# A megakernel decoder layer: residual loads and output stores issued by SyncE instead of GpSimd, and the mask rows of each score stack loaded behind its halves

## The chip, the cores and the metric

The kernel runs on one core of one Trainium2 chip. The metric is the device time of one execution in microseconds (us). Before the change it is 3115.05 us, the median of three runs (3112.53 to 3115.19). One execution was taken with the hardware profiler.

Engines are named as the profile names them: PE is TensorE (matmuls; PEld its weight loads), DVE VectorE, ACT ScalarE, POOL GpSimd, SP SyncE. SP computes nothing; it issues DMAs in program order, and each wait in that order holds back everything behind it. "Quad" below is a group of four heads, "batch" one of the 16 sequences.

## The reference

A decoder layer on x of 16 sequences x 256 tokens x 512, float32, in three phases:

```
x = x + attn(layernorm(x), w_q, w_kv, w_dense)                  # causal, 16 heads of 128, 4 groups
x = x + xattn(layernorm(x), ctx, mask, mask, Wq, bq, Wk, bk, Wv, bv)
x = x + ffn(layernorm(x), Wg, W1, W2, W3, bias)                 # 8 experts, top 2
```

The change lies in the middle phase. There a sequence is read as 256 channels x 512 positions, with 16 heads of 16 channels:

```
q = Wq @ target + bq;  k = Wk @ source + bk;  v = Wv @ source + bv     # then [16 heads, 16, 512]
dot  = q.T @ k / sqrt(16)
mask = target_mask[:, None] * source_mask[None, :]
dot  = mask * dot - (1 - mask) * 1e6
out  = (softmax(dot) * mask) @ v.T
```

## The kernel before

The three phases run one after the other. The first (lines 35 to 670) takes the trace to about 1413 us, the cross attention (`cross_attention_phase`, line 673) from there to 2485.5 us, the experts the rest.

In the cross attention each batch has four quads. For a quad, the scores of its four heads are single matmuls against a `stack`: 64 partitions for each half of the quad (`i` = 0, 1), holding three copies of 16 rows of split projections (high and low parts of q and k), 8 "aux" rows made from the mask, and, in the last two of these, the negative row maxima. PE makes the scores of every quad twice. "M" fills (`max_scores`, line 1515) feed the row maximum on DVE (`maximum`, line 1389); two quads later "E" fills (`exp_scores`, line 1527) feed the exponential on ACT (`exps`, line 1264), and `values_product` (line 1538) multiplies by v. One batch is 16 turns (4 quads x 4 blocks of 128 positions), and in quad q of batch b the M fills belong to quad q+2, so in the third quad of a batch they begin on quad 0 of the next batch. Before the first M of a quad PE waits for `stacked[quad]`, which all eight DMAs of that stack must have raised (line 1519). Between the turns PE also makes the projections of the next batch.

The stack is filled by SP:

- `stack_half(b, q, i)` (line 943): three DMAs of 128 KB, SBUF to SBUF, from `tile` (b_split) or, for quad 3, from its copy `late`.
- `stack_aux(b, q)` (line 953): two DMAs of 64 KB from DRAM (mask_rows_split), 8 rows each, one for each half.
- `stack_negmax(b, q)` (line 971): the maxima of quad q, after ACT has copied them (`nm_rows_done`).

The rest of SP's order, written out by hand in `body` (lines 1016 to 1079), brings inputs, masks and `late`, moves sums of exponentials out and their reciprocals through DRAM and back into `r_b` (`sums_out`, `reciprocals_out`, `reciprocals_in`). Four waits on `e_filled` in a batch let a quad's rows be overwritten once PE has made its E fills. The wait on `tile_low` (line 1047) is for POOL's last step on the next batch's q and k (`tile_low_part`, line 1119, the instruction at line 1111).

POOL finishes the output: `residual` (line 1149) multiplies o by the reciprocals (line 1152) and adds the residual `x_res` into `y` (line 1158). `store_y` (line 1145) writes y of a batch in four DMAs of 128 KB, `load_res` (line 1141) reads the next x_res in four more. In the kernel before POOL issues these eight itself, once a batch, after the last `residual` of the batch before (lines 1190 to 1192).

Of the kernel before, what the change touches and what calls it, by code (L numbers as in the profile page):

```python
# [12 lines left out]
F32 = mybir.dt.float32  # L13
# [659 lines left out]
def cross_attention_phase(nc, x1_seq, context_seq, mask, mask_cols, w_qT, b_q, w_kT, b_k, w_vT, b_v, aux_dram, rinv_dram, x2_seq):  # L673
# [10 lines left out]
    DH = 16  # L684
# [16 lines left out]
    with ExitStack() as ctx:  # L701
# [209 lines left out]
        with nc.Block() as block:  # L911
            @block.sync
            def _(sp):
# [38 lines left out]

                def stack_aux(b, q):

                    for i in range(2):
                        r = SIDE * i + AUX
                        sp.dma_start(stack[r:r + AUXROWS, q].bitcast(F32), aux_dram[b]).then_inc(stacked[q], 16)

                def stack_quad(b, q):

                    stack_aux(b, q)
                    for i in range(2):
                        stack_half(b, q, i)
# [25 lines left out]
                def reciprocals_in(g, q):  # L989
                    wait_alone(sp, r_stored, 16 * (g + 1), (consts, 4))  # L990
                    wait_alone(sp, y_done, g + 1, (consts, 4))
                    sp.dma_start(r_b[:, q, :], rinv_dram[q].rearrange("(j o t) -> j o t", j=HQ, o=1)
                                 .to_broadcast([HQ, 32, T])).then_inc(r_loaded[q], 16)

# [19 lines left out]
                stack_negmax(0, 0)  # L1014

                def body(b, first, tail, last):
# [3 lines left out]
                    stack_aux(b, 3)  # L1020
# [21 lines left out]
                    if not last:  # L1042
                        wait_alone(sp, e_filled, UNITS * (g + 1), (consts, 4))
                        stack_aux(b + 1, 0)
                    stack_negmax(b, 2)
                    if not last:
                        wait_alone(sp, tile_low, 4 * (b + 2), (consts, 4))
                        stack_half(b + 1, 0, 0)
# [9 lines left out]
                    if not last:  # L1058
                        wait_alone(sp, e_filled, UNITS * (g + 2), (consts, 4))
                        stack_aux(b + 1, 1)  # L1060
                        stack_half(b + 1, 1, 0)
# [5 lines left out]
                    reciprocals_in(g, 0)  # L1067

                    if not last:
                        wait_alone(sp, e_filled, UNITS * (g + 3), (consts, 4))  # L1070
                        stack_aux(b + 1, 2)
                        stack_half(b + 1, 2, 0)
# [10 lines left out]
                for back in (2, 1):  # L1083
                    reciprocals_out(QUADS * B - back, QUADS - back)
                    reciprocals_in(QUADS * B - back, QUADS - back)
                sp.wait_ge(y_stored, 16 * HQ * B)

            @block.gpsimd
            def _(pool):
# [47 lines left out]
                def rows(seq, b, j):  # L1137

                    return seq[b].rearrange("(q j d) t -> j d q t", q=QUADS, j=HQ)[j]

                def load_res(b):
                    for j in range(HQ):
                        nc.gpsimd.dma_start(x_res[32 * j:32 * j + DH, :, :], rows(x1_seq, b, j)).then_inc(xres_loaded, 16)

                def store_y(b):
                    for j in range(HQ):
                        nc.gpsimd.dma_start(rows(x2_seq, b, j), y[32 * j:32 * j + DH, :, :]).then_inc(y_stored, 16)

# [13 lines left out]
                pool.sem_inc(y_done, QUADS)  # L1162
# [7 lines left out]
                pool.wait_ge(xres_clear, 1)  # L1170
                load_res(0)
# [6 lines left out]
                def body(b, first, tail, last):  # L1178
# [9 lines left out]
                    if not first:  # L1188
                        residual(b - 1, g - 1, 3)
                        wait_alone(pool, y_done, g + QUADS, (consts, 5))  # L1190
                        store_y(b - 1)
                        load_res(b)
# [17 lines left out]
                pool.wait_ge(y_done, QUADS * B + QUADS)  # L1210
                store_y(B - 1)
# [1107 lines left out]
```

## Time and profile before

| what | value |
|---|---|
| median of 3 runs | 3115.05 us |
| the profiled execution | 3115.19 us, its span 3113.6 us |
| busy over the whole span | PE 2689.0 us (86%), DVE 1919.4 (62%), ACT 1348.5 (43%), POOL 1013.4 (33%) |
| mean granted PE clock | 0.93 |
| queue q1 (SP's DMAs) | 114016 packets, 201.88 MB, 29.8% of 16 engines' span |
| queue q0 (POOL's DMAs) | 22128 packets, 54.43 MB, 9.0% |

Shares of busy time average phases with different limits. In a timeline row the numbers are the start and the length; where an engine sat idle before the instruction, brackets say how long and who released it. For an instruction of SP, or of POOL's DMA issue, the length is the time of issuing it, not that of the transfer. The tool's granted clock is 1.00 at 2.4 GHz and 0.50 at 1.2 GHz.

### The profile page before, as it was taken

Reading aid. Unit: us, or ns where it says so; the run is one execution under the profiler, and the core shown is the slowest. Engines: PE = TensorE matmul, PEld = TensorE weight load, DVE = VectorE, ACT = ScalarE, POOL = GpSimd, SP = SyncE. Lnnn points to the kernel's source line nnn. Section 1 sums busy time; section 2 is a strip of 40 time slices with the busy share of each in tenths; the row PEclk is TensorE's granted clock in tenths of the full one; section 3 lists DMA queues with packets and bytes.
Section 4 is the critical chain, followed back from the end, with each engine's and each line's share of the span. In section 5 each row is a group of like instructions: output and inputs, shape, how many; then the busy total and the mean of one; then the engine's idle time right before and its main releaser. Section 6 shows DMA issues by size and latency. Waiting matters only on the chain. (4 is left out here: it accounts for less than half of the span.)

```text
span 3113.6 us, 49696 instructions
## 1 busy us (share of the span) xinstructions
PE 2689.0 (86%) x15042; PEld 1824.7 (59%) x15043; DVE 1919.4 (62%) x3963; ACT 1348.5 (43%) x2725; POOL 1013.4 (33%) x1157
## 2 busy tenths in 40 slices
PE   7999999999999999983888888888888434399997
PEld 6888888888888888862333333333333122166664
DVE  6555555666555555545887778787777278344443
ACT  4333334444343333331666766676666322122221
POOL 1111111222111111123344554555454346422222
PEclk9999999999999999995898999999999666699999
DMA  3111001121111110015677777776776254455554
GB/s 109 41 40 40 33 12 36 40 82 68 41 41 40 40 40 32 10 55 94 92 126 130 129 126 122 133 124 123 125 134 103 61 217 153 156 95 95 98 96 76
DMA packets 140431, 265.49 MB, mean 85 GB/s; under 512 B 39104, under 2 KB 42048, under 8 KB 138832
## 3 DMA queue, kind: packets, MB, share of 16 engines
q1 hardware_dynamic: 114016, 201.88, 29.8%
q0 software_dynamic: 22128, 54.43, 9.0%
q10 hardware_dynamic: 4224, 8.39, 0.7%
q8 instruction: 34, 0.56, 0.1%
q14 instruction: 29, 0.24, 0.0%
HBM read 139.43 MB, written 64.90 MB: 66 GB/s over the span
## 5 line engine op out<-in xcount | busy, mean ns | idle before, releaser
L1389 DVE TENSOR_REDUCE b_negmax<-b_ps_s 128x2 f32<-128x1024 f32 x512 | 618.2, 1221 | 175.5 <-PE b_ps_s L1523 170.0
L1264 ACT ACTIVATE b_probs<-b_ps_s 128x1024 f32<-128x1024 f32 x512 | 516.9, 1021 | 251.3 <-PE b_ps_s L1534 249.5
L255 POOL TENSOR_SCALAR probs<-probs,rinv 128x256 f32<-128x256 f32 x256 | 242.1, 946 | 1099.8 <-DVE rinv L407 1099.8
L1523 PE MATMUL b_ps_s<-b_stack 54*128 54x512 f32 x1024 | 235.7, 457 | 106.8 <-DMA b_stack<-b_split 52.6
L289 ACT ACTIVATE probs<-ps_s,negmax 128x128 f32<-128x128 f32 x256 | 94.2, 368 | 478.5 <-DVE negmax L400 478.5
L1545 PE MATMUL b_ps_o<-b_probs,b_v_stack 128*32 128x512 f32 x2048 | 294.6, 649 | 5.2 <-ACT b_probs L1264 5.2
L1534 PEld LDWEIGHTS b_ps_s<-b_stack 56*128 56x128 f32 x1024 | 99.4, 191 | 330.8 <-issue 177.2
L1534 PE MATMUL b_ps_s<-b_stack 56*128 56x512 f32 x1024 | 259.3, 505 | 34.7 <-DVE b_negmax L1389 17.3
L511 PE MATMUL ps_proj<-xT_h,wq_h 128*128 128x512 f32 x512 | 215.8, 422 | 0.0
L2124 POOL DMA_INDIRECT out<-e_y,e_place_int x71 | 110.5, 1556 | 304.1 <-DMA out<-e_y,e_place_int 261.7
L1523 PEld LDWEIGHTS b_ps_s<-b_stack 54*128 54x128 f32 x1024 | 104.9, 201 | 164.5 <-ACT b_probs L1264 78.3
L511 PE MATMUL ps_proj<-xT_h,wq_l 128*128 128x512 f32 x512 | 201.2, 393 | 0.0
L511 PE MATMUL ps_proj<-xT_l,wq_h 128*128 128x512 f32 x512 | 199.9, 390 | 0.0
L2163 DVE TENSOR_TENSOR e_xT_l<-e_ps_x,e_xT_h 128x512 fp32r<-128x512 f32 x71 | 49.1, 691 | 232.5 <-ACT e_xT_h L2139 232.5
L1152 POOL TENSOR_TENSOR b_out_tiles<-b_o_sb,b_out_tiles 128x512 f32<-128x512 f32 x64 | 82.4, 1288 | 333.4 <-DMA b_out_tiles<-row_sum_inverses 333.4
L511 PE MATMUL ps_s<-kT_h,qT_h 128*128 128x128 f32 (+1 forms) x512 | 164.7, 322 | 0.0
L511 PE MATMUL ps_d<-wd_h,cT_h 128*128 128x512 f32 x384 | 157.6, 410 | 1.4 <-DVE cT_l L356 1.4
L407 DVE RECIPROCAL rinv<-rowsum 128x2 f32<-128x2 f32 x256 | 42.2, 165 | 179.2 <-ACT probs L291 179.1
L511 PE MATMUL ps_d<-wd_h,cT_l 128*128 128x512 f32 x384 | 150.5, 392 | 0.0
L511 PE MATMUL ps_d<-wd_l,cT_h 128*128 128x512 f32 x384 | 150.0, 391 | 0.0
L511 PE MATMUL ps_s<-kT_l,qT_h 128*128 128x128 f32 (+1 forms) x512 | 142.7, 279 | 0.0
L356 DVE TENSOR_TENSOR pT_l<-ps_pT,pT_h 128x384 fp32r<-128x384 f32 x256 | 140.5, 549 | 2.6 <-ACT pT_h L284 2.6
(269 smaller groups left out, 6786.4 us busy)
## 6 DMA issues: line engine op xcount, KB each, us to landing
b_stack<-b_split SPq DMA_DIRECT2D x288, 128.0 KB
e_row<-rows_by_expert SPq DMA_DIRECT2D x71, 258.0 KB, 2.6
x_in<-in_x SPq DMA_DIRECT2D x16, 1024.0 KB, 7.5
x<-acc SPq DMA_DIRECT2D x16, 1024.0 KB, 5.0
b_out_tiles<-row_sum_inverses SPq DMA_DIRECT2D x64, 256.0 KB
b_stack<-b_late SPq DMA_DIRECT2D x96, 128.0 KB
acc<-in_x SPq DMA_DIRECT2D x8, 1024.0 KB, 5.9
acc<-x SPq DMA_DIRECT2D x8, 1024.0 KB, 5.6
```

Source lines behind the costliest of these rows:

```text
L255: nc.gpsimd.tensor_scalar(probs[:, s, P:3 * P], probs[:, s, P:3 * P], rinv[:, s, 1:2], None, ALU.mult).then_inc(probs_done, 1)
L289: nc.scalar.activation(probs[:, s, 0:P], ps_s[s][:, 0:P], ACT.Exp, bias=negmax[:, s, 0:1], accum_out=rowsum[:, s, 0:1])
L356: return nc.vector.tensor_tensor(dst, ps, h.bitcast(F32), ALU.subtract)
L511: ins = nc.tensor.matmul(out, w[a][w_at], m[b][m_at], start=st, stop=en)
L1152: nc.gpsimd.tensor_tensor(r_b[:, q, :], o_sb[:, q, :], r_b[:, q, :], ALU.mult).then_inc(o_scaled, 1)
L1264: nc.scalar.activation(probs[:, k % 2, p, :, :], ps[:], ACT.Exp, scale=0.25).then_inc(e_done, 1)
L1389: nc.vector.tensor_reduce(negmax[:, k, p, :], ps[:], AX.X, ALU.max, negate=True).then_inc(m_reduced, 1)
L1523: ins = nc.tensor.matmul(ps[:, i, :], stack[rows, quad, 0, p, k * P:(k + 1) * P], stack[rows, quad, 1, p, :], start=True, stop=True)
L1534: ins = nc.tensor.matmul(ps[:, i, :], stack[rows, q, 1, p, k * P:(k + 1) * P], stack[rows, q, 0, p, :], start=True, stop=True)
L1545: ins = nc.tensor.matmul(ps_o[32 * h:32 * h + 32, :], v_stack[:, k, HQ * q + h, :], probs[:, k % 2, h // 2, h % 2, :], start=(k == 0), sto ...
L2124: nc.gpsimd.indirect_dma_start(out, bass.IndirectOffsetOnAxis(place_int[i][:], 0), y[i][:], None, compute_op=ALU.add).then_inc(y_out, 16)
L2163: nc.vector.tensor_tensor(xT[1][:], ps_x[i][:], xT[0][:].bitcast(F32), ALU.subtract).then_inc(x_low, 1)
```

## The change

1. `stack_aux` is gone. Each `stack_half` issues the aux DMA of its own half, after its three copies. So an aux DMA no longer goes out ahead of the half it belongs to, but behind it.
2. For quad 0 of the next batch the wait on `tile_low` and the first half move ahead of `stack_negmax(b, 2)`.
3. `load_res` and `store_y` move from POOL to SP, with the same DMAs. In the loop they stand behind `reciprocals_in(g, 0)`, with a wait for the last `residual` of the batch before; the first load stands behind the prologue's `stack_negmax(0, 0)`, the last store at the end of SP's program.
4. `reciprocals_in` no longer waits on `y_done`, and `y_done` loses its head start of four.

```
@@ SP
                 def stack_half(b, q, i):
...
                         sp.dma_start(stack[r:r + DH, q, :, :, :].bitcast(F32),
                                      of[src, query:key + 1:key - query].bitcast(F32)).then_inc(stacked[q], 16)
-
-                def stack_aux(b, q):
-
-                    for i in range(2):
-                        r = SIDE * i + AUX
-                        sp.dma_start(stack[r:r + AUXROWS, q].bitcast(F32), aux_dram[b]).then_inc(stacked[q], 16)
+                    r = SIDE * i + AUX
+                    sp.dma_start(stack[r:r + AUXROWS, q].bitcast(F32), aux_dram[b]).then_inc(stacked[q], 16)
...
                 def reciprocals_in(g, q):
                     wait_alone(sp, r_stored, 16 * (g + 1), (consts, 4))
-                    wait_alone(sp, y_done, g + 1, (consts, 4))
...
                 stack_negmax(0, 0)
+                sp.wait_ge(xres_clear, 1)
+                load_res(0)
...
                     if not last:
+                        wait_alone(sp, tile_low, 4 * (b + 2), (consts, 4))
                         wait_alone(sp, e_filled, UNITS * (g + 1), (consts, 4))
-                        stack_aux(b + 1, 0)
+                        stack_half(b + 1, 0, 0)
                     stack_negmax(b, 2)
-                    if not last:
-                        wait_alone(sp, tile_low, 4 * (b + 2), (consts, 4))
-                        stack_half(b + 1, 0, 0)
                     sums_out(g, 0)
...
                     reciprocals_in(g, 0)
+                    if not first:
+                        wait_alone(sp, y_done, g, (consts, 4))
+                        store_y(b - 1)
+                        load_res(b)
 
                     if not last:
                         wait_alone(sp, e_filled, UNITS * (g + 3), (consts, 4))
-                        stack_aux(b + 1, 2)
                         stack_half(b + 1, 2, 0)
@@ POOL
-                pool.sem_inc(y_done, QUADS)
...
-                pool.wait_ge(xres_clear, 1)
-                load_res(0)
...
                     if not first:
                         residual(b - 1, g - 1, 3)
-                        wait_alone(pool, y_done, g + QUADS, (consts, 5))
-                        store_y(b - 1)
-                        load_res(b)
```

Two places of SP's order are spoken of below. The first, in the loop, is ahead of quad 0 of the next batch (b_split is `tile`, mask_rows_split the aux rows, b_nm_rows the maxima, b_o_sb the sums). Before:

```order
L930 DMA b_mask_r<-in_mask 128x1x16
L30 ISA
L957 ISA
L957 DMA b_stack<-mask_rows_split 8x2048 x2
L30 REGISTER_ALU
L975 DMA b_stack<-b_nm_rows 2x2x512 x2
L30 REGISTER_ALU
L950 DMA b_stack<-b_split 16x2x1024 x3
L983 DMA b_sums<-b_o_sb 128x1x16
L950 DMA b_stack<-b_split 16x2x1024 x3
```

Now, with what each waits for:

```order
L930 DMA b_mask_r<-in_mask 128x1x16
L30 REGISTER_ALU
L30 ISA [waits b_tile_low,b_consts]
L950 DMA b_stack<-b_split 16x2x1024 [waits b_e_filled,b_consts]
L950 DMA b_stack<-b_split 16x2x1024 x2
L953 ISA
L953 DMA b_stack<-mask_rows_split 8x2048
L30 REGISTER_ALU
L970 DMA b_stack<-b_nm_rows 2x2x512 [waits b_nm_rows_done,b_consts]
L970 DMA b_stack<-b_nm_rows 2x2x512
L978 DMA b_sums<-b_o_sb 128x1x16 [waits b_consts,b_r_done,b_o_out]
L950 DMA b_stack<-b_split 16x2x1024 x3
```

The first half went ahead of the maxima; an aux DMA stands behind each half (that of the second half is the next row). The second place is SP's order between quad 1's stack and the first half of quad 2's. Before:

```order
L950 DMA b_stack<-b_split 16x2x1024 x3
L30 REGISTER_ALU
L992 DMA b_out_tiles<-row_sum_inverses 128x1x512
L30 REGISTER_ALU
L957 DMA b_stack<-mask_rows_split 8x2048 x2
L950 DMA b_stack<-b_split 16x2x1024 x3
```

Now; four rows like the one at L999 and four like the one at L995 stand there, of which the last of the one and the first of the other are in this piece:

```order
L999 DMA out<-b_out_tiles 16x4x512
L995 ISA
L995 DMA b_out_tiles<-x1 16x4x512
L995 ISA
L995 DMA b_out_tiles<-x1 16x4x512
L995 ISA
L995 DMA b_out_tiles<-x1 16x4x512
L995 ISA
L995 DMA b_out_tiles<-x1 16x4x512
L30 REGISTER_ALU
L950 DMA b_stack<-b_split 16x2x1024 [waits b_e_filled,b_consts]
L950 DMA b_stack<-b_split 16x2x1024 x2
```

The eight DMAs that left POOL stand in one row ahead of quad 2's stack.

## Rows read from the trace of the kernel before

**Rows 1.** Stretches: busy us per engine (instructions), granted clock, DMA share, GB/s.

```profile
1461.30:2374.60 913.30, 790.22 (x4670) 320.97 (x4670) 722.34 (x858) 595.78 (x697) 452.91 (x587) 0.92 0.72 122
...
1950.00:1959.00 9.00, 9.00 (x68) 4.56 (x65) 7.06 (x7) 5.18 (x6) 5.29 (x8) 1.00 0.76 108
```

**Rows 2.** PE's waits from 1461.3 to 2374.6: total us, times, longest.

```profile
PE b_ps_s L1523 <- DMA b_stack<-b_split: 50.5, 15, 11.4
```

**Rows 3.** Timeline of PE in batch 8: start, length, instruction, idle before it.

```profile
1941.26 0.49 PE L1534 MATMUL b_ps_s<-b_stack 56*128 56x512 f32 x2 [0.88 <-ACT b_probs L1264]
1944.59 0.79 PE L1523 MATMUL b_ps_s<-b_stack 54*128 54x512 f32 x2 [2.84 <-DMA b_stack<-b_split]
```

**Rows 4.** Stretches from one such wait's end to the next.

```profile
1944.60:2005.30 60.70, 53.03 (x320) 21.61 (x320) 48.03 (x58) 41.05 (x48) 32.28 (x42) 0.95 0.73 128
2005.30:2068.00 62.70, 54.77 (x322) 22.11 (x322) 48.09 (x58) 41.06 (x48) 32.31 (x42) 0.91 0.73 124
```

**Rows 5.** Timeline of SP ahead of quad 0's stack, batch 8.

```profile
1931.32 0.65 SPq L930 DMA_DIRECT2D b_mask_r<-in_mask  x1
1932.31 0.69 SPq L957 DMA_DIRECT2D b_stack<-mask_rows_split  x2
1933.18 1.42 SPq L975 DMA_DIRECT2D b_stack<-b_nm_rows  x2
1934.78 1.96 SPq L950 DMA_DIRECT2D b_stack<-b_split  x3
1936.89 1.07 SPq L983 DMA_DIRECT2D b_sums<-b_o_sb  x1
1938.00 2.60 SPq L950 DMA_DIRECT2D b_stack<-b_split  x3
```

**Rows 6.** Timeline of POOL there.

```profile
1932.67 1.28 POOL L1111 TENSOR_TENSOR b_split<-b_raw_q,b_split 128x512 fp32r<-128x512 f32 x1 [0.65 <-ACT b_split L1251]
```

**Rows 7.** DMA of 1936 to 1944: packets, MB, share of 16 engines.

```profile
q1 hardware_dynamic: 432, 1.02, 101.3%
```

**Rows 8.** Timeline of the last batch: a second half and the matmul that waited.

```profile
2397.79 1.93 SPq L950 DMA_DIRECT2D b_stack<-b_split  x3
...
2403.70 0.19 PEld L1523 LDWEIGHTS b_ps_s<-b_stack 54*128 54x128 f32 x2 [0.41 <-DMA b_stack<-b_split]
```

**Rows 9.** Timelines of SP and POOL around the second place, batch 8.

```profile
1953.64 1.30 POOL L1158 TENSOR_TENSOR b_out_tiles<-b_out_tiles 128x512 f32<-128x512 f32 x1
1955.74 0.59 SPq L992 DMA_DIRECT2D b_out_tiles<-row_sum_inverses  x1
1958.32 2.37 POOL L1143 DMA_DIRECT2D b_out_tiles<-x  x4
1959.66 1.72 SPq L957 DMA_DIRECT2D b_stack<-mask_rows_split  x2
```

**Rows 10.** Quad 2's second half and its first M: batches 7, 8 and 9.

```profile
1906.99 1.96 SPq L950 DMA_DIRECT2D b_stack<-b_split  x3
1913.23 0.40 PE L1523 MATMUL b_ps_s<-b_stack 54*128 54x512 f32 x2
...
1967.52 1.97 SPq L950 DMA_DIRECT2D b_stack<-b_split  x3
1974.38 0.40 PE L1523 MATMUL b_ps_s<-b_stack 54*128 54x512 f32 x2
...
2029.19 1.96 SPq L950 DMA_DIRECT2D b_stack<-b_split  x3
2036.92 0.39 PE L1523 MATMUL b_ps_s<-b_stack 54*128 54x512 f32 x2
```

**Rows 11.** DMA of 1957.5 to 1965: packets, MB, share of 16 engines.

```profile
q0 software_dynamic: 370, 1.02, 65.6%
q1 hardware_dynamic: 210, 0.52, 29.4%
```

**Rows 12.** Timelines of the prologue: POOL's first loads, PE's first M.

```profile
1448.50 2.36 POOL L1143 DMA_DIRECT2D b_out_tiles<-x  x4 [0.33 <-POOL b_out_tiles L1169]
...
1461.31 1.22 PE L1523 MATMUL b_ps_s<-b_stack 54*128 54x512 f32 x4 [11.45 <-DMA b_stack<-b_split]
```

More of the change, by code:

```diff
@@ L951, in stack_half @@
                                      of[src, query:key + 1:key - query].bitcast(F32)).then_inc(stacked[q], 16)
-                def stack_aux(b, q):
-                    for i in range(2):
-                        r = SIDE * i + AUX
-                        sp.dma_start(stack[r:r + AUXROWS, q].bitcast(F32), aux_dram[b]).then_inc(stacked[q], 16)
+                    r = SIDE * i + AUX
+                    sp.dma_start(stack[r:r + AUXROWS, q].bitcast(F32), aux_dram[b]).then_inc(stacked[q], 16)
                 def stack_quad(b, q):
-                    stack_aux(b, q)
                     for i in range(2):
@@ L990, in reciprocals_in, with rows, load_res, store_y @@
                     wait_alone(sp, r_stored, 16 * (g + 1), (consts, 4))
-                    wait_alone(sp, y_done, g + 1, (consts, 4))
                     sp.dma_start(r_b[:, q, :], rinv_dram[q].rearrange("(j o t) -> j o t", j=HQ, o=1)
                                  .to_broadcast([HQ, 32, T])).then_inc(r_loaded[q], 16)
+                def rows(seq, b, j):
+                    return seq[b].rearrange("(q j d) t -> j d q t", q=QUADS, j=HQ)[j]
+                def load_res(b):
+                    for j in range(HQ):
+                        sp.dma_start(x_res[32 * j:32 * j + DH, :, :], rows(x1_seq, b, j)).then_inc(xres_loaded, 16)
+                def store_y(b):
+                    for j in range(HQ):
+                        sp.dma_start(rows(x2_seq, b, j), y[32 * j:32 * j + DH, :, :]).then_inc(y_stored, 16)
                 load_xc(0)
@@ L1019, in body @@
                         wait_alone(sp, e_filled, UNITS * g, (consts, 4))
-                    stack_aux(b, 3)
                     wait_alone(sp, late_copied, 16 * (b + 1), (consts, 4))
@@ L1059, in body @@
                         wait_alone(sp, e_filled, UNITS * (g + 2), (consts, 4))
-                        stack_aux(b + 1, 1)
                         stack_half(b + 1, 1, 0)
@@ L1085, in _ @@
                     reciprocals_in(QUADS * B - back, QUADS - back)
+                sp.wait_ge(y_done, QUADS * B)
+                store_y(B - 1)
                 sp.wait_ge(y_stored, 16 * HQ * B)
@@ L1135, in values @@
                     ins.then_inc(v_done, 1)
[L1137 to L1147, printed above, removed]
                 def residual(b, g, q):
@@ L1209, in _ @@
                 residual(B - 1, QUADS * B - 1, 3)
-                pool.wait_ge(y_done, QUADS * B + QUADS)
-                store_y(B - 1)
             @block.scalar
```

## The prediction

> **What bounds the kernel now.** I first read the busy shares by stretch. The change touches only the cross attention. In its steady part, 913 us long [rows 1], PE is busy 790 us, DVE 722, ACT 596, POOL 453, and the DMA engines 0.72 of the time. PE comes closest to being the bound, but it is not always busy, so the next view is what PE waits for. Only one item there is a DMA: 50.5 us in 15 waits, all before a matmul of line 1523 [rows 2], the M fills. One of these waits is the prologue's 11.45 us [rows 12]; that leaves 39.05 us in 14 waits, 2.8 us each, one per batch. A fifteenth, in the last batch, falls just outside the stretch, so I reckon with 15.
>
> The timeline shows which one it is. In batch 8 PE starts an E fill at 1941.26 and then stands 2.84 us until 1944.59, when the first M of the next batch's quad 0 finds its stack complete [rows 3]. From 1950 to 1959 PE is busy for 9.00 of 9.00 us [rows 1]. So when this wait ends later, nothing on PE makes the time good: each extra us lengthens the batch by about one. SP's order ahead of this stack is the place to price first. Second comes the stack of quad 2, which does not stall PE now, and I ask how close it is.
>
> The clock has a part too. From one such wait's end to the next takes 60.7 us at a mean granted clock of 0.95 and 62.7 us at 0.91 [rows 4], with PE's matmuls of 0.79 us right behind the wait [rows 3] where the same shape takes 0.50 elsewhere. The time at 1.2 GHz follows the idle time of PE, and more of it cost 2.0 us in a batch.
>
> **Part 1: SP's order ahead of quad 0's stack.** Before: two aux DMAs at 1932.31 (0.69 us), the maxima (1.42), the first half (1.96), the sums (1.07), the second half from 1938.00 (2.60) [rows 5]. PE is released at 1944.59, 6.6 us after the second half's first issue. A second half that meets no backlog takes 5.9 us from issue to release: 2397.79 to 2403.70 [rows 8]. The 0.7 us between is backlog: from 1936 to 1944 the DMA engines are full (101.3%) for 1.02 MB [rows 7], about 1.0 us per 128 KB.
>
> Now: SP is free at 1931.97 but waits for POOL's last `tile_low_part`, which ends at 1933.95 [rows 6]. The first half starts at about 1934.05, 0.7 us earlier than 1934.78. Then come 1.96 for it, 0.35 for one aux (half of 0.69), 1.42 for the maxima, 1.07 for the sums and some 0.5 of gaps: the second half starts at 1939.35, 1.35 us later than before. From there 5.9 us to the end of its three copies give 1945.25, and its aux DMA, now last, adds 0.35 (its issue) to 0.6 (64 KB at the rate of [rows 7] is 0.5). That is 1945.6 to 1945.85, or +1.0 to +1.3 us.
>
> The other bound takes the transfers as the limit. They start 0.7 us earlier, but two aux DMAs that ran in idle time before (1932.3 to 1934.8) now stand among the copies: 128 KB, 1.0 us, if both count, 0.5 if the second runs beside the last copy. That gives +0.3 or -0.2 us. The later of the two bounds decides, since both the issue and the transfer must be done. I take +1.1, and keep -0.2 to +1.3. Times 15: **+16.5 us** (-3 to +19.5).
>
> The maxima of quad 2 now go out behind the first half, at about 1936.5 to 1938. At 1.0 us per 128 KB the half and its aux are through by about 1939.5. The E fill that needs the maxima starts at 1941.26 [rows 3], and even if it were late, PE would stand until 1944.59 or more anyway. I take nothing; without that cover it would be about 1 us a batch.
>
> **Part 2: eight DMAs more on SP ahead of quad 2's stack.** In batch 8 SP ends `reciprocals_in` at 1956.33 and stands until 1959.66 for PE's E fills [rows 9]. The eight new DMAs go here. POOL issues four such in 2.37 us [rows 9], SP three of 16 partitions in 1.96 [rows 5]: 0.6 to 0.65 each, 4.8 to 5.2 us in all, of which 3.3 are covered. The new wait on `y_done` is for a POOL instruction that ends at 1954.94, 1.4 us before SP comes; free as long as neither moves by more. So quad 2's first half starts at 1961.5 instead of behind aux DMAs that take 1.72 here. The half ends at 1961.5 + 1.96 + 0.35 = 1963.8, where it ended at 1959.66 + 1.72 + 0.05 + 1.96 = 1963.4. Its second half goes out 0.4 to 0.5 us later, and its aux DMA adds 0.35 to 0.6: the stack is ready about 1.0 us later.
>
> How much room is there? Second half's issue plus 5.9, against the first M [rows 10]: 1912.9 against 1913.23 (0.3 us), 1973.4 against 1974.38 (1.0), 2035.1 against 2036.92 (1.8). So a delay of 1.0 gives a new wait of 0.7, 0 and 0, some 0.3 on average: **+4.5 us** over 15. Bounds: 0 if the issues hide, and 1.0 a batch, +15, if the 1.4 us ahead of `y_done` is used up.
>
> A rule of the Trainium skill bears on this. In the trace POOL's queue moves its 1.02 MB at 65.6% of the engines while SP's gets 29.4% beside it [rows 11]. The skill (DMA: Bandwidth & Descriptors, Queues, rings and completion order) says that each DMA engine takes turns between the queues that have work; the two rows are such sharing. Put on one queue, the megabyte would go ahead of the stack instead of beside it, and by the rule the stack's first copies would start behind it. From the row, 65.6% of 7.5 us is 4.9 us of engines for the megabyte; issued from 1956.4, with 2.9 us of latency (5.9 less three copies at 1.0), it is through by about 1964.2, while the second half goes out at 1968. The rule changes who goes first and not this sum.
>
> **Part 3: POOL.** It loses about 4.9 us of issuing a batch (2 x 2.37 and gaps [rows 9]) at a mean load of 453 in 913 us [rows 1]. PE's waits name no POOL instruction, so this is worth 0; what follows on POOL (the next context's low part, `residual`) comes a few us earlier, into idle time.
>
> **Part 4: the prologue.** POOL's first loads, 512 KB from 1448.50, run while PE waits 11.45 us for quad 0's stack [rows 12]. They now go out behind the prologue's stacks. At 4.9 us a megabyte that frees up to 2.5 us: **-2.5 us**, once (0 to -2.5). The last store changes its issuer and nothing else, 0. The wait dropped from `reciprocals_in` was for work four quads back, 0.
>
> **The clock.** A wait 40% longer may hold the 1.2 GHz longer. If two more of the batches go from 60.7 to 62.7 us [rows 4], it is **+4 us** (0 to +18, if the nine or so short batches all do).
>
> **The sum.** 16.5 + 4.5 - 2.5 + 4 = 22.5 us. The profiled execution took 3115.19 us (span 3113.6), the median is 3115.05, so its own time serves: 3137.7, say **3138 us**. By the parts' bounds the forecast case runs from 3115 to 3165.
>
> **The rivals.**
>
> - *SP becomes the bound.* Place: the eight DMAs and the `y_done` wait ahead of quad 2's stack. POOL's `residual` waits for reciprocals that come through SP's own queue, behind the late copy and both halves, so each delay of part 1 moves `y_done` too. If it comes 1.5 us or more behind SP, the 5.2 us of issues start later, and quad 2 stalls in every batch, by about 2 us, with a second stretch of 1.2 GHz at 1 to 2 us. 15 x (1.1 + 2 + 1) = 60: 3175 us. Against it: 1.4 us of margin and 3.3 of cover [rows 9].
> - *It is hidden.* The transfers, not the issues, end last at quad 0 (backlog of 0.7 us [rows 5, 8] speaks for it), so +0.3 at most, and quad 2's room takes the rest: 15 x 0.2 - 2.5 = 0 or 1 us, 3115 us.
> - *Faster.* Quad 0's first half starts 0.7 us earlier and the sums and maxima are issued faster than their 1.07 and 1.42. PE's wait falls by 0.2 to 0.5 us and some 62.7 us batches become 60.7: -15 x 0.35 - 3 x 2 - 2.5 = -14 us, 3101. It decides if the second half goes out before 1938.0, or if backlog alone fixes its end. Against it: between the first half and the second stand 2.8 us of other issues now, where 1.07 stood.
> - *The change does not do what it says.* SP's order shows the eight DMAs and the moved half, so I leave no chance for this.
>
> Another rule speaks for "no price": the Trainium skill (DMA: Bandwidth & Descriptors, Issuing engines are not separate DMA queues) says that the choice of the issuing engine only matters for the time of initiating, usually small beside the transfer. Here that time is 5.2 us [rows 5, 9] against 3.3 of cover, so the trace agrees on what moves but not that it is small; by the rule alone part 2 would be 0 and the sum 3133.
>
> **How the numbers follow.** Forecast case 0.53, SP the bound 0.17, hidden 0.17, faster 0.13. A measurement tells about 0.2% (6.2 us) from no change. Slower is the forecast case and the first rival, 0.70; same 0.17; faster 0.13. The range goes from 3105, which takes in "hidden" and a part of "faster", to 3175, the middle of "SP the bound".
>
> **What would show it.** Part 1: PE's wait before the first M of quad 0 at about 3.9 us instead of 2.8, with SP's second half about 5.2 us behind the end of POOL's low part. Part 2: eight issues on SP of 0.6 us each, no visible wait for `y_done`, and small new waits for quad 2 in the batches with least room. Part 4: 11.45 down to about 9. The forecast is wrong if quad 0's wait stays at 2.8 or falls, if the time at 1.2 GHz changes much more than by two batches, or if other waits of PE, for ACT or DVE, shrink by what these grow.

## The result, and the profile of the changed kernel

| | kernel before | changed kernel |
|---|---|---|
| median of the runs made with it, us | 3115.01 (4 runs) | 3213.03 (4 runs, 3204.22 to 3221.28) |
| ratio, 95% interval | 1 | 1.029 (1.0262 to 1.032) |
| profiled execution, us (span) | 3115.19 (3113.6) | 3204.09 (3202.3) |
| mean granted clock over the span | 0.930 | 0.918 |

The changed kernel is 2.9% slower. The forecast was 3138 us, with a range up to 3175: the direction held, the size did not, and the result lies outside the range. The ratio rests on all 22 recorded executions of the changed kernel (3186.10 to 3221.28 us), of which the four in the table are among the slower; their medians alone lie 98 us apart, 3.1%. The two profiled executions differ by 88.9 us, 2.85%, so they can be compared with each other.

From the page of the changed kernel, the lines that the change touches: busy time of each engine, the DMA queues (packets, MB, share of 16 engines), and two groups (busy us, mean ns of one, then idle time ahead of them and what ended most of it).

```profile
PE 2722.2 (85%) x15042; PEld 1833.2 (57%) x15043; DVE 1922.2 (60%) x3963; ACT 1350.6 (42%) x2725; POOL 946.8 (30%) x1029
...
q1 hardware_dynamic: 124256, 218.66, 32.4%
q0 software_dynamic: 15984, 37.64, 6.1%
...
L1513 PE MATMUL b_ps_s<-b_stack 54*128 54x512 f32 x1024 | 244.5, 475 | 169.2 <-DMA b_stack<-mask_rows_split 115.3
...
L1150 POOL TENSOR_TENSOR b_out_tiles<-b_o_sb,b_out_tiles 128x512 f32<-128x512 f32 x64 | 82.6, 1291 | 412.4 <-DMA b_out_tiles<-row_sum_inverses 412.1
```

L1513 is the M fill, line 1523 before. What it waits for has become longer, and has changed its name: the last DMA into the stack is now an aux copy. L1150 is `residual`; the reciprocals that it waits for end its wait, but PE does not wait for it.

**Where the time went.** I take the steady part, from the first M of quad 0 in batch 1 to that of batch 15, 14 periods. The columns are the stretch, its length, then busy us and count for PE, PEld, DVE, ACT, POOL, then the granted clock, the DMA share and GB/s. First the changed kernel: the whole part, and two periods of it.

```profile
1511.00:2465.80 954.80, 781.20 (x4482) 310.92 (x4482) 679.56 (x808) 578.38 (x672) 389.64 (x470) 0.89 0.68 111
1918.90:1988.40 69.50, 56.51 (x320) 22.29 (x320) 48.25 (x58) 41.24 (x48) 28.10 (x34) 0.87 0.68 111
1988.40:2055.80 67.40, 55.13 (x322) 21.98 (x322) 48.78 (x58) 41.36 (x48) 28.14 (x34) 0.91 0.70 115
```

And the same part of the kernel before:

```profile
1511.80:2374.60 862.80, 750.57 (x4480) 304.02 (x4480) 677.77 (x808) 574.74 (x672) 444.30 (x577) 0.93 0.72 123
```

The part grew by 92.0 us (954.8 - 862.8), which is all of it: the prologue ends 0.8 us earlier and the rest behind batch 15 is some 2.5 us shorter. PE is busy 30.6 us longer with the same matmuls (4482 against 4480), at a clock of 0.89 against 0.93. The other 61.4 us are idle time of PE. DVE and ACT do the same work in the same time (within 4 us). POOL has 55 us less to do and nothing is gained by it.

What PE waits for, between 1500 and 2460 us (us in total, times, longest), of the changed kernel:

```profile
PE b_ps_s L1513 <- DMA b_stack<-mask_rows_split: 101.0, 27, 4.7
PE b_ps_s L1513 <- ACT b_probs L1254: 44.1, 85, 0.7
PE b_ps_s L1524 <- DVE b_negmax L1379: 15.2, 16, 1.7
PE b_ps_s L1524 <- DMA b_stack<-b_nm_rows: 10.2, 9, 1.4
```

and the one row of before, over the same window, that the first answers to (as [rows 2] without the prologue):

```profile
PE b_ps_s L1523 <- DMA b_stack<-b_split: 41.1, 15, 2.9
```

Waits for a stack went from 15 to 27, and from 41 to 101 us. Quad by quad, ahead of the first M: quad 0's wait was 2.74 us in the mean of 15 batches and is 4.53; quad 2's was 0 in all 15 and is 2.74, in 14 of them. Over 14 periods that is 25 + 38 = 63 us, against 61.4 us of new idle time. So the account is: 25 us at quad 0, 38 at quad 2, and 31 us by which the same matmuls took longer at the lower granted clock.

**One batch of SP's queue.** The timeline of the changed kernel around batch 8 (start, us, engine, line, operation, count, and in brackets the idle time before it and what ended it; SPq is SP's queue of DMA issues). L950 is `stack_half`, L953 its aux copy, L970 the maxima, L978 the sums, L986 and L982 the reciprocals in and out, L999 the stores, L995 the loads.

```profile
1974.45 1.28 POOL L1121 TENSOR_TENSOR b_split<-b_raw_q,b_split 128x512 fp32r<-128x512 f32 x1 [0.66 <-ACT b_split L1241]
1975.95 1.98 SPq L950 DMA_DIRECT2D b_stack<-b_split  x3
1978.13 1.02 SPq L953 DMA_DIRECT2D b_stack<-mask_rows_split  x1
1979.34 1.39 SPq L970 DMA_DIRECT2D b_stack<-b_nm_rows  x2
1980.90 0.59 SPq L978 DMA_DIRECT2D b_sums<-b_o_sb  x1
1981.53 1.92 SPq L950 DMA_DIRECT2D b_stack<-b_split  x3
...
1988.44 0.80 PE L1513 MATMUL b_ps_s<-b_stack 54*128 54x512 f32 x2 [4.62 <-DMA b_stack<-mask_rows_split]
...
1999.70 1.14 SPq L986 DMA_DIRECT2D b_out_tiles<-row_sum_inverses  x1
2001.12 2.86 SPq L999 DMA_DIRECT2D out<-b_out_tiles  x4
2004.20 3.12 SPq L995 DMA_DIRECT2D b_out_tiles<-x  x4
2007.50 2.07 SPq L950 DMA_DIRECT2D b_stack<-b_split  x3
2009.68 1.14 SPq L953 DMA_DIRECT2D b_stack<-mask_rows_split  x1
2010.91 1.17 SPq L982 DMA_DIRECT2D row_sum_inverses<-b_r_out  x1
2012.26 1.40 SPq L970 DMA_DIRECT2D b_stack<-b_nm_rows  x2
2014.46 1.94 SPq L950 DMA_DIRECT2D b_stack<-b_split  x3
...
2021.45 0.50 PE L1513 MATMUL b_ps_s<-b_stack 54*128 54x512 f32 x2 [2.64 <-DMA b_stack<-mask_rows_split]
```

*Quad 0.* From the end of `tile_low` (1975.73) to the second half's issue are 5.8 us, and 6.9 more to the release of PE: 12.7, where before they were 10.6 (1933.95 to 1944.59 [rows 3, 6]). *Quad 2.* From quad 0's first M to the issue of quad 2's second half were 22.9 us (1944.59 to 1967.52 [rows 3, 10]) and are 26.0 now; then come 7.0 us to the release of PE, where the prediction reckoned 5.9 [rows 8] and 0.35 to 0.6 for the aux.

One kind of row stands out: an aux copy now takes SP 1.0 us. Over the whole run, minimum, median and maximum in ns, of the changed kernel

```profile
L953 SPq DMA_DIRECT2D b_stack<-mask_rows_split x128: 806/1018/1855, 1449.1 to 2507.6; - x128
```

and of the kernel before:

```profile
L957 SPq DMA_DIRECT2D b_stack<-mask_rows_split x128: 277/290/1929, 1446.5 to 2402.3; - x128
```

It is the same DMA, of the same bytes, 128 times. What differs is the place: behind three stack copies instead of ahead of them.

### The profile page after: what moved, and what is told of

It reads as the page before. It is cut to its first block and busy times, and to the rows that moved or that the text cites. A ratio compares the mean times of both kernels' runs of the same rounds, so it can differ in the third digit from the quotient of the medians.

```text
span 3202.3 us, 49614 instructions
## 1 busy us (share of the span) xinstructions
PE 2722.2 (85%) x15042; PEld 1833.2 (57%) x15043; DVE 1922.2 (60%) x3963; ACT 1350.6 (42%) x2725; POOL 946.8 (30%) x1029
## 5 line engine op out<-in xcount | busy, mean ns | idle before, releaser
L1513 PE MATMUL b_ps_s<-b_stack 54*128 54x512 f32 x1024 | 244.5, 475 | 169.2 <-DMA b_stack<-mask_rows_split 115.3
L1535 PE MATMUL b_ps_o<-b_probs,b_v_stack 128*32 128x512 f32 x2048 | 306.2, 673 | 6.8 <-ACT b_probs L1254 6.8
L1524 PEld LDWEIGHTS b_ps_s<-b_stack 56*128 56x128 f32 x1024 | 101.3, 195 | 339.9 <-issue 172.7
L1513 PEld LDWEIGHTS b_ps_s<-b_stack 54*128 54x128 f32 x1024 | 109.1, 209 | 230.1 <-issue 118.7
L1150 POOL TENSOR_TENSOR b_out_tiles<-b_o_sb,b_out_tiles 128x512 f32<-128x512 f32 x64 | 82.6, 1291 | 412.4 <-DMA b_out_tiles<-row_sum_inverses 412.1
```

The costliest lines, as they stand in the source:

```text
L1150: nc.gpsimd.tensor_tensor(r_b[:, q, :], o_sb[:, q, :], r_b[:, q, :], ALU.mult).then_inc(o_scaled, 1)
L1513: ins = nc.tensor.matmul(ps[:, i, :], stack[rows, quad, 0, p, k * P:(k + 1) * P], stack[rows, quad, 1, p, :], start=True, stop=True)
L1524: ins = nc.tensor.matmul(ps[:, i, :], stack[rows, q, 1, p, k * P:(k + 1) * P], stack[rows, q, 0, p, :], start=True, stop=True)
L1535: ins = nc.tensor.matmul(ps_o[32 * h:32 * h + 32, :], v_stack[:, k, HQ * q + h, :], probs[:, k % 2, h // 2, h % 2, :], start=(k == 0), sto ...
```

## The experiments

The change has three parts that can be had one by one: **aux** (the aux copy behind each half), **io** (loads and stores issued by SP instead of POOL) and **order** (quad 0's first half ahead of quad 2's maxima). The first six experiments are the kernels with one or two of the parts; with the kernel before and the changed one they make a full table. The kernel before varied a little between executions (3109.7 to 3133.8 us), so I compare ratios, each with the kernel before as it was timed beside that experiment.

**Each part alone.** *aux*, in the kernel before:

```
 def stack_half(b, q, i):
     ... three copies ...
+    r = SIDE * i + AUX
+    sp.dma_start(stack[r:r + AUXROWS, q].bitcast(F32), aux_dram[b]).then_inc(stacked[q], 16)
-def stack_aux(b, q): ...            # and its five calls
```

> The kernel before with one part of the change: each half's aux DMA issued behind its three copies instead of ahead of both halves. The changed kernel is 98 us slower; its trace shows PE waiting 4.3 to 4.7 us for quad 0's stack (2.8 before) and 2.3 to 3.4 us for quad 2's (none before), and an aux DMA issued right behind three copies takes SP about 1.1 us instead of 0.35. Theory A (the aux order costs most): about 1.1 us of issue between the halves and 1 us at the end of the stack, so quad 0 waits about 2 us longer and quad 2 about 1 us: 15 x 3 = 45 us, with the time at 1.2 GHz up to 60; 3160 to 3175. Theory B (the eight DMAs on SP cost most; the aux DMAs are short and hide): at most +10, 3115 to 3125.

Measured: 3142.42 us, ratio 1.0061 (1.0041 to 1.0081). Neither theory's range has it: the aux order alone costs less than half of what A said.

*io*, in the kernel before: `rows`, `load_res` and `store_y` go from POOL to SP with `sp.dma_start`, the first load and the last store stand as in the changed kernel, and into SP's body goes:

```
     reciprocals_in(g, 0)
+    if not first:
+        wait_alone(sp, y_done, g + QUADS, (consts, 4))
+        store_y(b - 1)
+        load_res(b)
```

> The kernel before with another part: the residual loads and the stores of y issued by SP at the changed kernel's place, aux DMAs ahead of the halves. Theory A: eight issues take about 6.2 us where 3.3 to 4.7 are covered, quad 2's stack has 0.3 to 1.8 us of room: a wait of about 1 us there, quad 0 as before: +15 to +25, 3130 to 3140. Theory B: quad 2 waits about 3 us a batch as in the changed kernel, with a second stretch of 1.2 GHz: +60 to +75, 3175 to 3190.

Measured: 3144.41 us, ratio 1.0063 (1.0027 to 1.0099), as theory A has it.

*order*, in the kernel before:

```
     wait_alone(sp, e_filled, UNITS * (g + 1), (consts, 4))
     stack_aux(b + 1, 0)
-stack_negmax(b, 2)
-if not last:
-    wait_alone(sp, tile_low, 4 * (b + 2), (consts, 4))
     stack_half(b + 1, 0, 0)
+stack_negmax(b, 2)
```

(with the `tile_low` wait put ahead of the one on `e_filled`).

> The kernel before with the third part alone: the wait for tile_low, both aux DMAs and the first half of quad 0 ahead of the maxima; stores and loads on POOL. The second half then starts about 1.2 us later, behind half, maxima and sums. Theory C (each part delays a stack, and only what is beyond its room is waited for; quad 0 has no room): PE's wait for quad 0 goes from 2.7 to 3.8 us as in the kernel that also had the stores and loads on SP, quad 2 waits for nothing: +15 to +20, 3130 to 3140. Rival: the earlier start of the transfers makes up for it, and the 16 us between the kernels with and without this order came from its meeting with the stores: +0 to +5.

Measured: 3139.25 us, ratio 1.0054 (1.0035 to 1.0074).

**Two parts together**, each the changed kernel with one part taken back (the wait for `y_done` ahead of the reciprocals in stands in these as before the change). Without *aux* (the two aux copies again ahead of the halves):

> The changed kernel with one part undone: the two aux DMAs of a quad again ahead of its halves (behind the waits for tile_low and e_filled); stores and loads on SP and the first half of quad 0 ahead of the maxima stay, and so does the old wait in reciprocals_in, which held nobody. Theory A: nearly all goes back; quad 0's wait about 3 us, quad 2's 1 us: 3130 to 3145. Theory B: 3180 to 3200, quad 2's wait stays at 3 us.

Measured: 3155.35 us, ratio 1.0117 (1.0086 to 1.0147): above A's range and far below B's.

Without *io* (loads and stores again on POOL):

> The changed kernel with the other part undone: stores and loads on POOL again; aux DMAs behind their halves and the first half of quad 0 ahead of the maxima stay. Theory A: quad 0's wait stays at 4.6 us and quad 2's is about 0.5: 3155 to 3175. Theory B: 3115 to 3135.

Measured: 3170.15 us, ratio 1.0148 (1.0123 to 1.0172).

Without *order*:

```
-    wait_alone(sp, tile_low, 4 * (b + 2), (consts, 4))
     wait_alone(sp, e_filled, UNITS * (g + 1), (consts, 4))
-    stack_half(b + 1, 0, 0)
 stack_negmax(b, 2)
+if not last:
+    wait_alone(sp, tile_low, 4 * (b + 2), (consts, 4))
+    stack_half(b + 1, 0, 0)
```

> The changed kernel with the third part undone: aux DMAs behind their halves and stores and loads on SP, but the maxima ahead of quad 0's first half as before. Alone the two parts cost 19 and 20 us. Additive: 3155. Theory C: quad 2's room (0.3 to 1.8 us, 1 on average) is used up once and not twice, so quad 2's wait is 0.2 + 0.8 + 1, about 2 us, quad 0's 3.4: 39 + 15 and some time at 1.2 GHz, 3170 to 3190.

Measured: 3192.69 us, ratio 1.0219 (1.0202 to 1.0236).

The whole table, with the mean wait of PE ahead of the first M of quad 0 and of quad 2 (15 batches of the profiled execution, counted from the timeline), the mean period, and the time at 1.2 GHz in the 14 periods, the sum of the stretches in which the trace has the granted clock at 0.50:

| parts | ratio | quad 0, us | quad 2, us | period, us | at 1.2 GHz, us |
|---|---|---|---|---|---|
| none (before) | 1 | 2.74 | 0 | 61.6 | 118 |
| aux | 1.0061 | 3.44 | 0.23 | 62.9 | 109 |
| io | 1.0063 | 2.72 | 0.84 | 64.6 | 160 |
| order | 1.0054 | 3.79 | 0 | 63.0 | 131 |
| io + order | 1.0117 | 3.78 | 1.31 | 64.3 | 129 |
| aux + order | 1.0148 | 4.61 | 0.26 | 64.6 | 133 |
| aux + io | 1.0219 | 3.45 | 2.59 | 66.7 | 194 |
| all (changed) | 1.029 | 4.53 | 2.74 | 68.2 | 214 |

Three things follow. At quad 0 the effects add: order is worth +1.05 us, aux +0.70, both +1.87, and io nothing. At quad 2 they do not: aux alone gives 0.23 us and io alone 0.84, but both 2.59. And in the time, *io + order* is the sum of its parts (1.17% against 0.63 + 0.54), though at quad 2 it waits 1.31 us, more than its parts, while *aux + io* is not (2.19% against 0.61 + 0.63). The surplus sits where aux and io meet, at quad 2. Its stack had room: second half's issue plus 5.9, as in [rows 10], gives 0.0 to 1.9 us before the first M in batches 2 to 15, 1.1 in the mean. Each part alone is mostly paid out of that room, but both draw on the same room, and it can be spent once. The order part, added to aux + io, brings 0.7%, about what it brings alone.

The two parts act at different steps of quad 2's stack. Counted from quad 0's first M and in the mean of 15 batches, its second half goes out at 23.0 us before and with *aux*, at 24.9 with *io* and at 25.4 with both. Where quad 2 waits, PE is released 6.0 us behind that issue in *io*, and 7.0 to 7.1 in *aux* and *aux + io*, whose aux copy stands behind it. So *aux* delays the stack by 1.1 us, *io* by 1.9, and both by 3.4. Delays of 1.1 and 1.9 less one room of 1.1 are 1.9 us of wait; 2.59 were measured. Most of the rest is that with both the second half leaves another 0.5 us later, and that PE gets to the place 0.4 us sooner.

PE's waits by line in three of them (the same window as above) show how the stack's row grows. Of *aux*,

```profile
PE b_ps_s L1514 <- DMA b_stack<-mask_rows_split: 56.7, 25, 3.8
```

of *io*,

```profile
PE b_ps_s L1524 <- DMA b_stack<-b_split: 53.4, 22, 2.8
```

of *aux + io*:

```profile
PE b_ps_s L1515 <- DMA b_stack<-mask_rows_split: 86.2, 28, 3.7
```

**Is it the issuing or the bytes?** The eight DMAs of *io* move 1 MB. The kernel before keeps its loads and stores on POOL here, and SP issues eight further DMAs at the same place. Each has 16 partitions x 4 runs of 16 bytes, which is 1 KB and not the 4 KB that the expectation names. (SP also waits for the eight of the batch before, which are long through.)

```
+def load_small(b):
+    for n in range(2):
+        for j in range(HQ):
+            sp.dma_start(small[32 * j:32 * j + DH, n, :, :],
+                         x1_seq[b].rearrange(...)[j][:, :, 0:4]).then_inc(small_in, 16)
...
     reciprocals_in(g, 0)
+    load_small(b)
```

> The kernel before, with eight DMAs more on SP at the changed kernel's place (behind the first reciprocals_in of a batch) that carry 4 KB each, 16 partitions x 4 runs of 16 bytes, into a tile nobody reads; stores and loads stay on POOL. It splits SP's issue time from the megabyte's turn in SP's queue. If the issues cost: as with the stores and loads on SP, quad 2 waits about 0.8 us and the time is +15 to +25, 3130 to 3140. If the bytes in the one queue cost: 3115 to 3120, no wait for quad 2.

Measured: 3172.82 us, ratio 1.0152 (1.0128 to 1.0176). That is above both ranges. In batch 8 the eight took SP 6.92 us (6.5 in the mean of 15 batches):

```profile
1984.31 6.92 SPq L1002 DMA_DIRECT2D b_small<-x  x8
```

The row of all 128 (KB each, median us to landing):

```profile
b_small<-x SPq DMA_DIRECT2D x128, 1.0 KB, 4.8
```

The eight of *io* took 6.0 there, from the start of the first row to the end of the second:

```profile
1968.06 2.85 SPq L1005 DMA_DIRECT2D out<-b_out_tiles  x4
1971.20 2.89 SPq L1001 DMA_DIRECT2D b_out_tiles<-x  x4
```

Quad 0's wait stayed at 2.73 us and quad 2's came to 1.86, in 13 of 15 batches. That is more than under *io*, with 1/128 of the bytes. So the price is SP's time of issue, and the megabyte as such is not needed for it. (What the megabyte does in SP's queue beyond that is not shown: in this kernel POOL's megabyte still runs beside the stack.) Not all of the 1.5% is these waits: the span grew by 59 us, of which the 14 periods have 41, the time up to batch 1 has 5.5 and the time behind batch 15 has 13, for which I have no cause.

**Does quad 0's stack set the pace the other way too?** If the end of this stack decides, a faster stack must win time. Six copies of 128 KB fill it, three that read the 16 partitions of one head and then three that read those of the next. Here quad 0's six go out in one go, the two sources in turn, where the first half stood:

```
+def stack_both(b, q):
+    for n, (query, key) in enumerate(PAIRS):
+        for i in range(2):
+            ... the copy (i, n) as in stack_half ...
...
-stack_half(b + 1, 0, 0)
+stack_both(b + 1, 0)
 sums_out(g, 0)
-stack_half(b + 1, 0, 1)
```

> The kernel before, with quad 0's six stack copies issued in one go at the first half's place and the two halves in turn, so that two copies next to each other read other partitions and write other partitions. Theory P: three copies in a row that read the same 16 partitions hold each other up (packets of 4096 bytes take 0.6 us there, some 0.16 where few are in flight), so alternating makes the stack ready sooner than the 9.7 us it takes now from the first issue; 6 or less would take PE's wait of 2.7 us away: 3060 to 3090. Theory Q: the 16 DMA engines are the limit whatever the order; ready after 8.5 to 9.5 us, a wait of 2 to 2.7 us: 3105 to 3120.

Measured: 3089.56 us, ratio 0.9896 (0.988 to 0.9913). Theory P's time holds, though quad 0 still waits about 1 us.

```profile
1917.27 3.99 SPq L961 DMA_DIRECT2D b_stack<-b_split  x6
...
1925.34 0.75 PE L1533 MATMUL b_ps_s<-b_stack 54*128 54x512 f32 x2 [1.08 <-DMA b_stack<-b_split]
```

From the first copy's issue to PE's release 8.07 us, before 9.81 (1934.78 to 1944.59 [rows 3, 5]). Two things were changed at once, so its control has the six in one go but not in turn (the two loops swapped):

> Control for the kernel with alternating halves (35 us faster than before): quad 0's six copies issued in one go at the same place, but first the three of one half, then the three of the other. Theory P (neighbouring copies that read the same partitions hold each other up): the gain is in the alternation, so PE's wait for quad 0 stays at 2.2 to 2.8 us; 3105 to 3120. Rival R (the gain came from the second half going out at 1936.8 instead of 1938, with the sums behind it): wait about 1 us and 3085 to 3095, as with alternation.

Measured: 3109.75 us over 10 runs, ratio 0.998 (0.9961 to 0.9998).

```profile
1932.20 5.25 SPq L961 DMA_DIRECT2D b_stack<-b_split  x6
...
1941.37 0.79 PE L1533 MATMUL b_ps_s<-b_stack 54*128 54x512 f32 x2 [2.19 <-DMA b_stack<-b_split]
```

9.17 us. Taking them in one go gives 0.2%, taking them in turn 0.8%. A third kernel leaves SP's order and all destinations as they were and only changes which partitions are read, in all four quads (its output is therefore not the reference's):

```
 for n, (query, key) in enumerate(PAIRS):
-    src = slice(base + DH * i, base + DH * (i + 1))        # ahead of the loop before
+    part = (i + n) % 2
+    src = slice(base + DH * part, base + DH * (part + 1))
```

> The kernel before with its order and its destinations, but in every half the three copies read from the two groups of 16 partitions in turn (first, second, first) instead of the same one three times. The stacks then hold the wrong heads' rows in part, so the output is not the reference's; the bytes, descriptors and waits are the same. If reading the same partitions holds the copies up: each half is through sooner, quad 0's wait is 1 to 2 us less than 2.7, 3080 to 3100. If it is the writing side or the DMA engines themselves: no change, 3110 to 3120.

Measured: 3094.03 us, ratio 0.9926 (0.9899 to 0.9952).

```profile
1929.42 1.95 SPq L951 DMA_DIRECT2D b_stack<-b_split  x3
...
1932.20 1.87 SPq L951 DMA_DIRECT2D b_stack<-b_split  x3
...
1937.62 0.50 PE L1524 MATMUL b_ps_s<-b_stack 54*128 54x512 f32 x2 [1.19 <-DMA b_stack<-b_split]
```

8.20 us, and the second half takes SP 1.87 us instead of 2.60 [rows 5]. So it is the reading: copies in a row that read the same 16 partitions hold one another up. The packets say so directly. Between the first copy's issue and PE's release the trace has 192 packets of 4096 bytes, and one took 0.60 us in the mean of batches 2 to 14 of the kernel before, 0.53 in one go, 0.38 in turn, and 0.39 where only the reading was changed. So the engines that the prediction found full at 101.3% [rows 7] were full of slow packets.

**The changed kernel with all its stacks in turn.** All quads use `stack_both`, with the two aux copies behind it:

> The changed kernel (stores and loads on SP, first stack, then maxima) with all quads' six copies in one go, the halves in turn, and both aux DMAs behind them. Theory C with P: the change cost what it did because its delays of 1 to 3 us met stacks without room. With a stack through about 2 us sooner and only one aux tail, quad 0's wait falls from 4.5 to 2 to 3 us and quad 2's from 2.7 to 0 to 1: most of the 98 us comes back, 3110 to 3150. Rival: SP's issue time alone is the limit in the changed kernel, so the copies' order does not matter: 3180 or more.

Measured: 3119.72 us over 10 runs, ratio 1.0003 (0.9983 to 1.0022). The waits ahead of the M fills are gone for quads 0 and 2, and with them the whole 2.9%. (Copies in turn, in one go, and the aux copies moved behind all six: in this kernel these three were not tried apart.) What is left is a wait of the E fill for the maxima, which now stand behind six copies and two aux:

```profile
PE b_ps_s L1531 <- DMA b_stack<-b_nm_rows: 71.6, 26, 5.3
```

**A better version.** The alternating six of quad 0 in the kernel before, and ahead of the maxima as the change has it:

```
     wait_alone(sp, e_filled, UNITS * (g + 1), (consts, 4))
     stack_aux(b + 1, 0)
-stack_negmax(b, 2)
...
+    stack_both(b + 1, 0)
+stack_negmax(b, 2)
 sums_out(g, 0)
```

> The kernel with quad 0's alternating copies and the changed kernel's order on top: the six copies (behind the aux DMAs and the wait for tile_low) ahead of the maxima. Nothing stands between the halves any more, so the earlier start by up to 0.7 us is a gain and not, as in the kernel before, a delay of the second half: quad 0's wait falls from 1.0 to about 0.3 us, 3070 to 3085. Rival: the maxima, now 4 us later, come late for quad 2's exponentials and take it back: 3090 to 3110, with a wait for b_nm_rows before line 1534's matmul.

Measured: 3080.74 us, ratio 0.9874 (0.9849 to 0.9899). Its median is the lowest of this study, but the interval overlaps that of the alternating six alone (0.988 to 0.9913), so what the order adds is not shown. Quad 0's M waits for nothing; the matmul ahead of it waits for the maxima instead. M fills still wait for their stack 12 times, nine of them at quad 2:

```profile
PE b_ps_s L1543 <- DMA b_stack<-b_nm_rows: 26.5, 17, 2.3
PE b_ps_s L1532 <- DMA b_stack<-b_split: 11.2, 12, 1.9
```

Most of the gain is clock. Over the 14 periods, 828.2 us instead of 862.8,

```profile
1513.20:2341.40 828.20, 724.64 (x4482) 297.74 (x4480) 696.26 (x812) 574.18 (x672) 444.77 (x578) 0.98 0.71 128
```

PE's idle time fell by 8.6 us and its busy time, for the same matmuls, by 26; the time at 1.2 GHz went from 118 to 37 us.

## Why the prediction was wrong

It named the right two places and the right resource, and mis-sized what stood there.

**What bounds the kernel: held.** An extra us of wait for quad 0's stack lengthened the batch by about one or a little more. *order* added 1.05 x 15 = 16 us of wait and cost 0.54%, 17 us; *aux* added 0.93 x 15 = 14 us and cost 19; the alternating copies took away 1.80 us at quad 0 and added 0.17 at quad 2, 24 us in all, and gave 32.

**Part 1, quad 0: right mechanism, term too small.** +1.1 us a batch was forecast, +1.8 came: 27 us instead of 16.5. The two steps in batch 8: from `tile_low` to the second half's issue 5.8 us instead of 5.4, since the aux took 1.02 instead of 0.35 (in turn the sums fell from 1.07 to 0.59), and from there to PE 6.9 us instead of 6.25 to 6.5, as the aux behind the second half costs again: 1.0 us where 0.35 to 0.6 were put (at quad 2, PE was released 7.0 us behind the second half's issue with it and 6.0 without). The order of the halves and maxima alone is worth +1.05, nearly all that I gave to the two; the aux comes on top with +0.7. The maxima were forecast to cost nothing. The E fill does wait 10.2 us for them in 9 waits, but right ahead of the longer wait for the stack, which covers this, as said.

**Part 2, quad 2: the step that failed.** The stack was forecast about 1.0 us late against 0.3 to 1.8 us of room, so 0.3 us a batch or +4.5 us. It came 2.74 us beyond the room: +41 us over 15 batches, and outside the bound of +15. The steps, relative to quad 0's first M, in batch 8:

| | forecast | measured |
|---|---|---|
| the eight DMAs start | 11.8 | 12.7 |
| they take SP, with gaps | 5.1 | 6.4 |
| quad 2's first half starts | 16.9 | 19.1 |
| from there to its second half | 6.5 | 7.0 |
| from there to PE | 6.25 to 6.5 | 7.0 |

No line is far off. The steps are late by 0.9, 1.3, 0.5 and 0.5 or more, together 3.2 us, on top of the 1.0 us that was reckoned with. The room had 1.0 us in this batch, which leaves 3.2; PE's own work up to there took 0.6 us longer, and 2.64 us were seen. A forecast of a difference between a delay and a small room takes the whole error of the delay, and my bounds (0 to 1.0 us a batch) did not carry those errors on. (Nor were the bounds added up rightly: by the parts they give 3110 to 3168, not 3115 to 3165. The result lies outside either.) The cause is the same in all: what I took as the price of an issue was its price elsewhere. The aux went in at 0.35 us, half of a pair that goes out ahead of everything. The row for a DMA behind a half stood in [rows 5], the sums at 1.07; in the changed kernel the sums take 0.59 at their new place, and the aux 1.02. The reciprocals in went in at 0.59 [rows 9] and take 1.14, now that they follow a half's aux. And POOL's four in 2.37 us [rows 9] were no measure for SP's, which take 2.86 and 3.12.

**The rule that spoke for "no price".** *io* alone cost 0.63%, and eight DMAs of 1 KB, which move next to nothing, 1.52%. The trace thus speaks against leaving the time of initiating out of the sum when the issuing queue stands ahead of a tight stack. The Trainium skill (DMA: Bandwidth & Descriptors, Issuing engines are not separate DMA queues) calls that time usually small; by it part 2 would have been 0, and here part 2 was the largest term, and *io* alone delayed its stack by 1.9 us. The other rule that the prediction took from the Trainium skill, on queues that take turns (DMA: Bandwidth & Descriptors, Queues, rings and completion order), changed no term, and the runs do not separate it: quad 2 waited longer with 8 KB more in front of it on SP's queue (1.86 us) than with the megabyte there (0.84).

**Part 3, POOL, and the `y_done` wait: held.** POOL's lighter load brought nothing. SP waited for `y_done` once in the whole run, 7.1 us, ahead of the last stores.

**Part 4, the prologue: right sign, washed out.** Quad 0's wait there fell from 11.45 to 6.15 us, more than the 2.5 forecast, and its first M came 3.5 us earlier, at 1457.8 against 1461.31. By batch 1 only 0.8 us of it were left.

**The clock: right sign, far too small.** +4 us was forecast, for two more batches like the slower ones of [rows 4]. The time at 1.2 GHz went from 118 to 214 us, and PE's busy time for the same matmuls rose by 30.6 us. The kernels that wait at quad 2 have most of it (small DMAs 146, *io* 160, *aux + io* 194, all 214 us), and *order* and *aux + order*, with their wait nearly all at quad 0, have 131 and 133. But *io + order* waits 1.31 us at quad 2 and has only 129. Nor does this time simply follow PE's idle time, as the prediction had it: with *aux* the idle time grew by 18 us and the time at 1.2 GHz went from 118 to 109. How much of a kernel's loss is the wait itself and how much the clock behind it was not tried apart.

**The rivals.** "SP becomes the bound", 3175 us, came nearest, and in its outcome it is what happened: quad 2 stalls in nearly every batch, with a second stretch at 1.2 GHz (28 such stretches in the 14 periods, 16 before). Its mechanism did not: it asked for a late `y_done`, and that was on time. The slower issue and the one room for two delays did what it had asked of `y_done`; it had been given 0.17. "Hidden" and "faster" are out.

**What remains open.** Why a DMA behind three copies takes SP longer was not tried apart. It is not only these copies: of the eight of *io* in batch 8 the first two took 0.37 and 0.35 us, the fourth to sixth 1.05, 0.83 and 0.84, and the last two 0.35 and 0.32. Alternating sources makes the packets shorter (0.38 us for 0.60) and the issue too (3.99 us for six against 5.25); how much each gives, and whether the places written matter too, stays open: the alternating kernel gains 1.0%, and the one that changes only what is read 0.7%, with intervals that overlap. The new waits account for the new idle time within 2 us in the changed kernel, but in *io* they are 12 us of 21. The ratio of loss to wait runs from about 1 to 1.7 over the kernels, and I cannot derive it.

## What to carry to other kernels

Price a DMA's issue by a row of the place where it will stand, behind the same burst, and not by the mean of its line. Where several edits feed one stack or one wait, sum their delays first and subtract the room once. And where the room is small beside the delay, carry the error of the delay into the range, since nothing damps it.

## What the runs showed of the hardware

- A DMA that SP issues behind three stack copies, and often the one behind it, took it about 1 us, whichever they are (in the rows shown: aux 1.02 and 1.14, sums 1.07 [rows 5], reciprocals in 1.14, out 1.17; the 128 aux copies 0.8 to 1.9), and 0.3 to 0.6 in other places (aux 0.29, sums 0.59).
- The time of issue does not follow the bytes: in batch 8 eight DMAs of 1 KB took SP 6.9 us, eight of 128 KB 6.0.
- Copies inside SBUF that read the same 16 partitions one behind the other slow each other: six of 128 KB took 9.2 us from the first issue to PE's release, and 8.1 us with two sources in turn. A packet of 4096 bytes took 0.53 and 0.38 us there, and 0.39 where only the partitions read were changed. The kernel took 0.998 of the time before with the one and 0.9896 with the other.
- Short waits can cost more than their own length: in the changed kernel 61 us more idle time of PE in 955 us went with 96 us more at 1.2 GHz and 31 us more of busy time for the same matmuls. With *aux* alone, 18 us more idle time went with no such rise.
